# A six-layer graph network: SAGE3's steps in another sequence, tables made between other layers, and part of the first pass's comparisons on GpSimd

## The diff under test

Three things are changed. In the first pass GpSimd makes the 784-column one-hot of tiles 1, 4 and 7 of every eight, from a copy of the places that ScalarE makes per four blocks, and the four narrow comparisons of a block become one tensor_tensor with broadcast operands on f16 places. In SAGE3 the stages of ScalarE and VectorE stand in another sequence (the stages' own work is the same). The tables between layers: norm_src alone is made after SAGE1; norm_dst (by a multiplication with 1/deg and one refinement instead of a reciprocal), norm_both and the root's bf16 parts after SAGE2; SyncE places the biases' parts after each SAGE layer, 12 small transfers each, and stores the roots after SAGE3 (before: all 36, and the roots, before SAGE3's loads).

```diff
+POOL_TILES = (1, 4, 7)
...
+        place_pq = sb("place_pq", [P, 2, TILES], F16)
+        pool_c = [sb(f"pool_c{q}", [P, UN * PAIR]) for q in range(RING // UN)]
...
-            def store_roots():
...
+            def place_bias(ph):
...
+                for i in range(RPP):
+                    for r in range(3):
+                        at = slice(9 * i + 3 * r, 9 * i + 3 * r + 3)
+                        sp.dma_start(b_gcn[l][at, i * D:(i + 1) * D], b_cuts[l][32 * r:32 * r + 3, :]).then_inc(s_roots, 16)
+                if ph == SAGE3:
+                    sp.wait_ge(s_root_parts, 1)
+                    for r in range(9):
+                        sp.dma_start(roots_of[:, r, :].rearrange("(n c) p -> c n p", c=ROOTS), root_t[r % 3][:, :, :]).then_inc(s_roots, 16)
...
             def layer(ph):
                 layer_stored(ph)
-                if ph == SAGE3:
-                    store_roots()
...
                 for_ring(sp, stages)
+                if ph in SAGES:
+                    place_bias(ph)
...
+            def count_tiles(t, k, r, b, u):
+
+                if k == 0:
+                    pool.wait_ge(s_pool_c, t + 1)
+                    passed(pool, "pool")
+                for n in (PAIR * k, PAIR * k + 1):
+                    if n in POOL_TILES:
+                        o = n % 4
+                        pool.wait_ge(s_oh_used[o], t * PAIR + (n // 4 + PAIR))
+                        passed(pool, "pool")
+                        pool.tensor_scalar(oh_c[o][:, :], iota16[:, :], pool_c[r // UN][:, n:n + 1], None, ALU.is_equal)\
+                            .then_inc(s_oh[o], 1)
...
-                    stages = [(15, rows_out_t), (16, stage_idx), (7, l_prod_out), (0, l_finish), (4, l_deviation)]
+                    stages = [(4, l_deviation), (14, rows_out_t), (15, stage_idx), (7, l_prod_out), (0, l_finish)]
...
-                        for h, places in ((0, dst_p), (1, src_p)):
-                            for n in range(PAIR):
-                                last_op = dve.tensor_scalar(oh_pq[k][:, h, n, :], iota16[:, 0:P], places[:, bass.ds(b * PAIR + n, 1)],
-                                                            None, ALU.is_equal)
-                        last_op.then_inc(s_pq[k], 1)
-
+                        dve.tensor_tensor(oh_pq[k][:, :, :, :], place_pq[:, :, bass.ds(b * PAIR, PAIR)].unsqueeze(3)
+                                          .to_broadcast([P, 2, PAIR, P]), iota16[:, 0:P].unsqueeze(1).unsqueeze(1)
+                                          .to_broadcast([P, 2, PAIR, P]), ALU.is_equal).then_inc(s_pq[k], 1)
+
+                    if u in POOL_TILES:
+                        return
...
-            def norms():
+            def refine(y, deg, value):
...
+            def source_norms():
...
-                for y, deg in ((norm_dst, deg_in), (norm_src, deg_out[:, :])):
-                    step(dve.reciprocal(y[:, :], y[:, :]))
...
-                step(dve.tensor_tensor(norm_both[:, :], norm_dst[:, :], norm_src[:, :], ALU.mult))
-                dve.reciprocal(root, norm_dst[:, :]).then_inc(s_root, 1)
+                step(dve.reciprocal(norm_src[:, :], norm_src[:, :]))
+                refine(norm_src, deg_out[:, :], 2)
+
+            def target_norms():
+
+                step(dve.tensor_tensor(norm_dst[:, :], norm_dst[:, :], inv_deg[:, :], ALU.mult))
+                refine(norm_dst, deg_in, 3)
+                dve.tensor_tensor(root, norm_dst[:, :], deg_in, ALU.mult).then_inc(s_root, 1)
+                dve.tensor_tensor(norm_both[:, :], norm_dst[:, :], norm_src[:, :], ALU.mult).then_inc(s_tables, 1)
...
-                    stages = [(0, l_invert), (1, l_differ), (7, load_starts), (6, fold_margin), (3, l_combine), (0, l_scale), (1, l_square),
-                              (2, l_residual), (0, l_shift), (1, l_add(0)), (7, add_first), (1, l_add(1)), (9, onehots), (7, add_second),
-                              (2, l_statistics)]
+                    stages = [(7, load_starts), (6, fold_margin), (7, add_first), (1, l_differ), (9, onehots), (1, l_square), (7, add_second),
+                              (1, l_add(0)), (3, l_combine), (1, l_add(1)), (2, l_residual), (0, l_invert), (2, l_statistics), (0, l_scale),
+                              (0, l_shift)]
...
                     if ph == SAGE1:
-                        norms()
+                        source_norms()
+                    if ph == SAGE2:
+                        target_norms()
```

More of the change, by code:

```diff
@@ L242, in build @@
         s_chk, s_chksum, s_flag, s_ready = sem("s_chk"), sem("s_chksum"), sem("s_flag"), sem("s_ready")
-        s_top, s_slots, s_placed = sem("s_top"), sem("s_slots"), sem("s_placed")
+        s_top, s_slots, s_placed, s_pool_c = sem("s_top"), sem("s_slots"), sem("s_placed"), sem("s_pool_c")
         s_keys, s_keys_t = sem("s_keys"), sem("s_keys_t")
@@ L324, in build @@
         int_a, int_b = [wb[:, k * TILES:(k + 1) * TILES].bitcast(I32) for k in range(2, 4)]
-        src_p, dst_p = [wa[:, k * TILES:(k + 1) * TILES] for k in range(4, 6)]
+        src_p, dst_p = place_pq[:, 1, :], place_pq[:, 0, :]
         block = ctx.enter_context(nc.Block())
@@ L478, in store_rows @@
                     store_out(b, is_last(b), result[k], s["stored"][k])
-            def store_roots():
-                sp.wait_ge(s_root_parts, 1)
-                for r in range(9):
-                    sp.dma_start(roots_of[:, r, :].rearrange("(n c) p -> c n p", c=ROOTS), root_t[r % 3][:, :, :]).then_inc(s_roots, 16)
+            def place_bias(ph):
+                l = LAYERS.index(ph)
                 sp.wait_ge(s_cut, 1)
[L486 to L490, removed]
+                for i in range(RPP):
[6 more added lines that the diff above has]
+                        sp.dma_start(roots_of[:, r, :].rearrange("(n c) p -> c n p", c=ROOTS), root_t[r % 3][:, :, :]).then_inc(s_roots, 16)
             def load_bias(ph, t, k, b):
@@ L629, in layer @@
                 for_ring(pool, [(0, gather)])
+            def count_tiles(t, k, r, b, u):
[9 more added lines that the diff above has]
+                            .then_inc(s_oh[o], 1)
             def fast():
+                for_ring(pool, [(0, count_tiles)])
                 for ph in LAYERS:
@@ L707, in finish, with norm_phase @@
                     last_op.then_inc(s["out_ready"], 1)
-            def norm_phase():
+            def norm_phase(counting):
                 def n_deviation(t, k, r, b, u):
@@ L714, in n_finish, with n_places @@
                     finish(NORM, t, k, r, b)
-                act.wait_ge(s_ready, 1)
-                for_ring(act, [(0, n_finish), (4, n_deviation)])
+                def n_places(t, k, r, b, u):
+                    if k == 0:
+                        last = POOL_TILES[-1]
+                        if not (isinstance(t, int) and t < RING // UN):
+                            act.wait_ge(s_oh[last % 4], (t - 1) * PAIR)
+                        act.copy(pool_c[r // UN][:, :], src_c[:, bass.ds(t * (UN * PAIR), UN * PAIR)]).then_inc(s_pool_c, 1)
+                act.wait_ge(s_ready, 1)
+                stages = [(0, n_finish), (4, n_deviation)]
+                if counting:
+                    act.wait_ge(s_placed, 1)
+                    stages = [(9, n_places)] + stages
+                for_ring(act, stages)
             def layer(ph):
@@ L784, in general_layer @@
                 if ph == SAGE3:
-                    stages = [(9, rows_out_t), (7, g_prod_out), (0, g_finish), (4, g_deviation)]
+                    stages = [(4, g_deviation), (9, rows_out_t), (7, g_prod_out), (0, g_finish)]
                 elif ph in SAGES:
@@ L800, in fast @@
             def fast():
-                norm_phase()
+                norm_phase(True)
                 roots()
@@ L804, in fast @@
                     if ph == SAGE3:
-                        act.wait_ge(s_tables, 3)
+                        act.wait_ge(s_tables, 4)
                     layer(ph)
             def general():
-                norm_phase()
+                norm_phase(False)
                 roots()
@@ L1081, in invert_degrees @@
                 dve.wait_ge(s_tables, 1)
-            def norms():
-                dve.wait_ge(s_sqrt, 2)
-                for y, deg in ((norm_dst, deg_in), (norm_src, deg_out[:, :])):
-                    step(dve.reciprocal(y[:, :], y[:, :]))
[L1089 to L1093, removed]
-                step(dve.tensor_tensor(norm_both[:, :], norm_dst[:, :], norm_src[:, :], ALU.mult))
-                dve.reciprocal(root, norm_dst[:, :]).then_inc(s_root, 1)
+            def refine(y, deg, value):
+                step(dve.tensor_tensor(factor, y[:, :], y[:, :], ALU.mult))
+                step(dve.tensor_tensor(factor, factor, deg, ALU.mult))
+                step(dve.tensor_scalar(factor, factor, -0.5, 1.5, ALU.mult, ALU.add))
+                dve.tensor_tensor(y[:, :], y[:, :], factor, ALU.mult).then_inc(s_tables, 1)
+                dve.wait_ge(s_tables, value)
```

(6 more changed lines are left out.)

## What the kernel has to compute

```python
def _layernorm(x, axis=-1, eps=1e-05):
    m = jnp.mean(x, axis=axis, keepdims=True)
    v = jnp.var(x, axis=axis, keepdims=True)
    return (x - m) / jnp.sqrt(v + eps)
...
def _sage_layer(x, src, dst, Wl, bl, Wr):      # three of them, relu after the first two
    ssum = segment_sum(x[src], dst)
    deg = segment_sum(ones, dst)
    return (ssum / clip(deg, 1.0)[:, None]) @ Wl + bl + x @ Wr
...
def _graph_conv(x, W, b, src, dst, norm_src, norm_dst, n_nodes, act):   # three, relu after two
    h = x @ W
    m = h[src] * norm_src[:, None]              # norm_src = rsqrt(deg_out)[src]
    agg = segment_sum(m, dst)
    out = agg * norm_dst[:, None] + b           # norm_dst = rsqrt(deg_in)
...
h = maximum(_layernorm(x), 0)
x = x + sage3(sage2(sage1(h)))
h = maximum(_layernorm(x), 0)
x = x + gcn3(gcn2(gcn1(h)))
```

## Where the time went without the edit

| what | value |
|---|---|
| time, median of 3 runs (lowest to highest) | 4877.14 us (4863.67 to 4879.93) |
| the profiled execution's own time | 4867.57 us |
| its span | 4865.7 us |
| busy over the span: TensorE, VectorE, ScalarE, GpSimd | 81%, 81%, 69%, 51% |
| first pass, of each 120 us (480 to 600 us): TensorE, VectorE, ScalarE | 76.52, 118.53, 81.90 us |
| SAGE3, of each 120 us (2280 to 2400 us): TensorE, VectorE, ScalarE | 95.96, 86.66, 82.16 us |
| SAGE2, of each 120 us (1560 to 1680 us): TensorE, VectorE, ScalarE | 116.90, 101.34, 108.33 us |

### Its profile

The page is one execution under the profiler, slowest core; times in us unless marked ns, Lnnn a source line. Parts: engine busy times, 40 slices in busy tenths (PEclk is TensorE's granted clock), DMA queues, the critical chain, the costliest instruction groups (busy, mean ns, idle before and its releaser), DMA issues.

```text
span 4865.7 us, 131352 instructions
## 1 busy us (share of the span) xinstructions
PE 3937.0 (81%) x25907; PEld 3169.7 (65%) x25907; DVE 3923.6 (81%) x11005; ACT 3366.1 (69%) x9803; POOL 2503.5 (51%) x2380
## 2 busy tenths in 40 slices
PE   0056668999979999957777888879998999988888
PEld 0011117999979999946565666667776777766666
DVE  6999997888888888847767777767886787878888
ACT  0056668999968998846666666667776777766666
POOL 2000005666646666534333434357776777777775
PEclk9965558999989999989999999989999999999999
DMA  2056666666646666556767677678887888789998
GB/s 62 0 166 221 213 218 187 201 199 202 202 140 202 200 199 202 184 160 213 215 213 218 210 219 218 210 229 247 250 252 218 249 253 249 238 283 314 311 313 281
DMA packets 594774, 1041.48 MB, mean 214 GB/s; under 512 B 127956, under 2 KB 129684, under 8 KB 594699
## 3 DMA queue, kind: packets, MB, share of 16 engines
q1 hardware_dynamic: 518283, 883.84, 55.5%
q0 software_dynamic: 76416, 156.83, 13.3%
HBM read 628.11 MB, written 412.67 MB: 214 GB/s over the span
## 4 chain that ended last, share of the span: by engine, by line
DVE 24%; issue 22%; PE 20%; ACT 14%; DMA 7%; DVEq 5%; POOL 3%; ACTq 2%; SPq 1%; POOLq 0%
PE bank L1540 8%; DVE ring L1294 5%; ACT part L675 5%; DMA slot_rows<-h_b,idx_four 4%; PE bank L1547 4%; DVE bn L1166 3%; POOL slot_rows L625 3%; DMA slot_rows<-h_a,idx_four 3%; DVE onehot L1254 2%; PE bank L1572 2%; ACT result L694 2%; DVE xt_sb L1032 2%; ACT ring L736 2%; ACT result L699 2%; ACT xt_sb L735 2%
## 5 line engine op out<-in xcount | busy, mean ns | idle before, releaser
L625 POOL DMA_INDIRECT slot_rows<-h_a,idx_four x1176 | 1234.3, 1050 | 1727.6 <-issue 1128.6
L625 POOL DMA_INDIRECT slot_rows<-h_b,idx_four x1176 | 1244.4, 1058 | 585.2 <-issue 513.0
L1294 DVE TENSOR_TENSOR ring<-ring,bank 128x368 f32 x2352 | 1251.6, 532 | 157.1 <-DVE ring L1294 78.4
L1254 DVE TENSOR_SCALAR onehot<-cst,slot_place 128x368 fp32r<-128x368 f32 x2352 | 890.5, 420 | 7.3 <-issue 4.2
L1572 PE MATMUL bank<-cst,x_rows 128*128 128x128 f32 x4704 | 720.5, 277 | 90.2 <-DMA x_rows<-h_a 48.7
L675 ACT ACTIVATE part<-bank,inv_deg 128x128 f32<-128x128 f32 x2352 | 675.4, 375 | 137.9 <-PE bank L1547 133.3
L1554 PE MATMUL bank<-onehot,slot_hi 128*128 128x368 f32 x1960 | 739.9, 377 | 20.3 <-issue 7.1
L736 ACT COPY ring<-bank 128x512 f32<-128x512 f32 x1176 | 713.6, 607 | 21.7 <-PE bank L1572 21.7
L1540 PEld LDWEIGHTS bank<-w_l,ring 128*128 128x128 f32 x4704 | 627.5, 198 | 108.6 <-issue 73.0
L1540 PE MATMUL bank<-w_g,ring 128*128 128x128 f32 x4704 | 684.0, 289 | 0.0
L1540 PE MATMUL bank<-w_l,ring 128*128 128x128 f32 x4704 | 649.0, 283 | 32.5 <-issue 21.7
(11 more groups left out here) (172 smaller groups left out, 4647.4 us busy)
## 6 DMA issues: line engine op xcount, KB each, us to landing
h_a<-result SPq DMA_DIRECT2D x588, 256.0 KB
x_rows<-h_a SPq DMA_DIRECT2D x588, 256.0 KB
h_b<-result SPq DMA_DIRECT2D x588, 256.0 KB
x_rows<-h_b SPq DMA_DIRECT2D x588, 256.0 KB
res_rows<-x SPq DMA_DIRECT2D x198, 256.0 KB
res_rows<-residual SPq DMA_DIRECT2D x196, 256.0 KB
out<-result SPq DMA_DIRECT2D x195, 256.0 KB
keys<-x SPq DMA_DIRECT2D x192, 256.0 KB, 3.5
```

Source lines behind the costliest of these rows:

```text
L625: pool.indirect_dma_start(slot_rows[k][:, j, :], None, H_IN[ph][:, :], bass.IndirectOffsetOnAxis(ap=idx_four[r // UN][:, k * PAIR + j:k * ...
L1254: last_op = dve.tensor_scalar(onehot[k][:, j, :], place_iota, slot_place[:, bass.ds(b * PAIR + j, 1)], None, ALU.is_equal)
L1294: return dve.tensor_tensor(at, at, slot_banks(ph, k)[j][:, 0:WIN].rearrange("d (i p) -> d i p", i=RPP), ALU.add)
```

## Forecast, written ahead of the run

Bound stage by stage: VectorE paces the first pass, the order of waits SAGE3, with lone table work and small transfers between layers. 4877 - 60 - 75 - 15 = 4727 us, between 4650 and 4810.

## Timing with the edit

Faster: a run takes 1.5% less time than it did.

The changed kernel takes 4798.05 us (median of 4 runs, 4795.58 to 4799.81) against 4874.96 us for the kernel before; the ratio is 0.9845, with a 95% interval of 0.9827 to 0.9863. It is 77 us faster, inside the range of the prediction and about half of the gain that was forecast.

What follows compares the result with a forecast made beforehand.

Steps and rivals of the forecast that it cites:

- The first pass: forecast 60 us shorter: First pass, paced by VectorE: moving three of eight wide comparisons to GpSimd and merging the narrow ones gains 60 us.
- The count of VectorE's own work: First pass: 0.31 us per block off for the wide comparisons, perhaps 0.05 for the narrow; about 70 us over 196 blocks.
- 10 were forecast: First pass: one broadcast operation in place of four narrow comparisons, worth perhaps 0.05 us per block over 196 blocks.
- the step that took 10 us off for interference between GpSimd and VectorE: First pass: the gain of about 70 us was counted as 60 us, for some interference between the two engines.
- The guess that GpSimd has 2.7 us for each comparison and can keep up: First pass: GpSimd has 2.7 us per comparison, six times VectorE's 419 ns, so it should keep up.
- its strongest way to the other side: First pass grows some 50 us by SBUF blocking, SAGE3's 88 us return elsewhere: about 4910 us; chance of slower 0.07.
- SAGE3: forecast 75 us shorter: SAGE3, bound by the order of waits: most of VectorE's 88 us before the reciprocal and a little of the combine's wait.
- The other half of the reason, that the deviation should be asked for first: SAGE3: ScalarE made the deviation last in its step; the new sequence asks for it first, part of the 75 us.
- The step that said the scaled copies and the combine would stay the limiting loop: SAGE3: after the gain of 75 us, the scaled copies and the combine are left as the loop that limits.
- The borders: forecast 15 us: Between layers: about 35 us back, about 20 us lost to the root tables' stores, 15 us gained in all.
- 35 forecast: Borders between layers: fewer reciprocals and transfers spread over three borders give back about 35 us.
- 20 forecast: Border ahead of GCN1: the root tables' stores, now placed there, take about 20 us back.

## Review

### Why the prediction was right and where it failed

The forecast was 4727 us, and 4798.05 us was measured. Its direction and range held, but its sum of 150 us gained was twice the 77 us found, because one of its three terms had the wrong sign: 101 us too much there, against 10 us too little for SAGE3 and 11 us too little for the borders.

**The first pass: forecast 60 us shorter, measured 41 us longer (467.7 to 508.8 us). This is the failed step.** The count of VectorE's own work had the right sign. Three wide comparisons fewer and one operation for the narrow ones do shorten it: with the narrow ones alone changed the pass took 459.5 us, 8.2 us less (10 were forecast), and with GpSimd's comparisons cut to 98 of 784 columns, which leaves those one-hots incomplete, it took 432.4 us. What failed was the step that took 10 us off for interference between GpSimd and VectorE. The guess that GpSimd has 2.7 us for each comparison and can keep up was close: one takes 2.56 us, against 0.42 on VectorE. But each one holds one VectorE operation for 0.57 us on average, while all that it spares VectorE is the 0.33 us between the starts of such a comparison and of the operation behind it (the forecast counted 0.42 us, its whole duration). Per group of four blocks that is 3 x 0.57 - 3 x 0.33 = +0.72 us, and another 0.36 us because tile 7, now GpSimd's, used to fill VectorE's wait for the deviation (0.12 to 0.48 us). Over the 49 groups the two make 53 us, an estimate from these rows; taking the share back gave 49.3 us in the pass and 50.7 us in the time (4747.33 us). The prediction had this as its strongest way to the other side, "the two block each other in SBUF and the pass grows by some 50 us", and gave it too little weight: it had no row for GpSimd's comparison. VectorE was busy 118.53 of 120 us in this pass before, so there was next to no idle time to take up a hold. That the total stayed inside the range with a term of the wrong sign owes something to luck: the range was wide (4650 to 4810 us), and the other two terms came out larger than forecast.

That VectorE's holds, and not GpSimd's slow series or the loop through ScalarE's copy, are the cause is shown by three runs. With ScalarE's copy of the places moved four blocks later, so that it no longer waited for GpSimd, the pass kept its length (508.5 us) and its holds. With two comparisons on GpSimd, which then idled half the time, it took 475.1 us, still 15.6 us over the pass with none. With comparisons of 98 columns, as many per block, no VectorE operation of the pass was held and the pass was the shortest of all. The second and the third were run only once, but the steps (33.7 and 76.4 us) are far beyond the 4 us by which the changed kernel's runs differ.

The Trainium skill, page "GPSIMD Engine Reference", section "1. Specifications", says that GpSimd's SBUF interfaces are shared with VectorE and contend with VectorE instructions in a 2-port mode or with two SBUF inputs. The trace agrees for additions of two SBUF tensors, which were held (0.19 to 0.84 us); the other held operations were f16 comparisons from SBUF to SBUF (0.42 to 0.91 or 0.98 us), and no run shows in which mode they ran. The 512-column operation with two SBUF inputs kept its 666 to 689 ns in all 196 cases, but it was never under way from 0.6 to 1.1 us after the start of a GpSimd comparison, which is where the held ones were, so it can't speak against the page. Only one operation was held per GpSimd comparison, and only until 1.15 to 1.66 us after its start, not to its end at 2.56 us. The same page, section "4.1 Engine selection", calls GpSimd roughly line-rate for elementwise work with one input. This comparison has one tensor input and took 2557 ns against VectorE's 419, so the measurement decides.

**SAGE3: forecast 75 us shorter, measured 84.7 us (1044.7 to 960.0 us). Right in size and, on VectorE's side, in its cause.** VectorE had waited 88.0 us before its reciprocal, mostly for the standard deviation, because the reciprocal stood first in the step. With both old sequences in the changed kernel SAGE3 took 1058.8 us, and with VectorE's new and ScalarE's old one 933.9 us: VectorE's new sequence alone is worth 124.9 us, and the reciprocal's wait goes from 90.6 us to 0. With ScalarE's new sequence and, of VectorE's, only the reciprocal, scale and shift moved late, SAGE3 took 973.5 us, so that the new places of the ring additions, combine and statistics are worth the last 13.5 us beside it. The late reciprocal is thus the largest part. Its exact share is open, because no run has it alone with ScalarE's old sequence. The other half of the reason, that the deviation should be asked for first, was wrong: ScalarE's new sequence costs 26.1 us of the 124.9 (933.9 to 960.0 us). With it ScalarE stands 70.6 us before the deviation until its input is there, with the row copies and results queued behind. It also makes the row copies one block less far ahead (14 blocks instead of 15), and no run tells the two apart. The closeness of 75 to 84.7 us is thus partly luck: a larger gain on VectorE's side and a loss on ScalarE's that nobody had forecast. The step that said the scaled copies and the combine would stay the limiting loop also failed: the combine's wait of 178.6 us went to 0, and VectorE now waits 169.5 us at the ring addition.

**The borders: forecast 15 us, measured 26.2 us.** The terms had the right signs: 40.7 us back at the two borders of SAGE2 (35 forecast), 14.5 us lost at the border to GCN1 (20 forecast). No run changed the borders alone, so their cause is read from the traces and not shown by an experiment. The rows that carry it are VectorE's lone work between SAGE1 and SAGE2, before and after (groups by line, 1398 to 1430 us and 1438 to 1460 us):

```profile
L1088 DVE RECIPROCAL norm_src<-norm_src 128x784 f32<-128x784 f32 x1 | 5.1, 5053 | 0.0
L1095 DVE RECIPROCAL keys<-norm_dst 128x784 f32<-128x784 f32 x1 | 5.1, 5053 | 0.0
L1088 DVE RECIPROCAL norm_dst<-norm_dst 128x784 f32<-128x784 f32 x1 | 5.0, 5044 | 0.0
```

```profile
L1124 DVE RECIPROCAL norm_src<-norm_src 128x784 f32<-128x784 f32 x1 | 5.0, 5047 | 0.0
```

Three reciprocals of 784 columns at 5.05 us each became one, and the rest of the tables moved to the next border. There VectorE now ends them at 2116.67 us, and TensorE starts the next layer at 2117.05 us, after 5.85 us of waiting for its loads, so they stand beside those and not ahead of them. At that border SyncE used to spend 33.5 us issuing 45 small transfers ahead of SAGE3's loads; 12 are left, 8.6 us. The 21 that now stand ahead of GCN1's loads take 16.7 us, and that border grew by 14.5 us.

The main cause of the measured outcome is thus VectorE's new sequence in SAGE3, above all the late reciprocal. It is worth 124.9 us, and ScalarE's new sequence costs 26.1 us of them; 98.8 us are left between the profiled executions of the old and new sequences, 84.7 us against the kernel before. The borders added 26.2 us. The first pass gave back 41.1 us, because GpSimd's share costs 49.3 us there.

### What to carry to other kernels

Work moved from a saturated VectorE to GpSimd is paid for by what VectorE loses while GpSimd runs: compare the lengthening of VectorE's operations per GpSimd instruction (0.57 us here) with what one instruction spares it (0.33 us), in one run, before counting any gain. In an engine's fixed sequence put the use of a value late (VectorE's reciprocal). Putting its production first can cost: an in-order engine that asks early for something that isn't ready holds back everything behind it, as ScalarE did for 70.6 us. Small transfers ahead of a layer's first load can delay the whole layer: here 16.7 us of issuing went with a border 14.5 us longer. No run tried them at another place.

### What the runs showed of the hardware that was not expected

- GpSimd's f16 comparison with a per-partition value took 2557 ns for 784 columns and 879 ns for 98, which by these two points alone would be 2.45 ns per column over a fixed part of about 0.64 us (an estimate). The 784 columns take VectorE 419 ns, a sixth.
- Each long GpSimd comparison held exactly one VectorE operation (131 of 131), the one under way 0.9 to 1.07 us after its start, until 1.15 to 1.66 us after it; 134 short ones of 879 ns held none.
- VectorE's reciprocal takes 5047 ns for 784 f32 columns, where a multiplication of two tensors of that size takes 976 ns.
